# Head 0's loads split by sequence and issued while the projection still runs

### What does this kernel compute?

```python
qx = split_head(x @ Wq.T)
kx = split_head(x @ Wk.T)
vx = split_head(x @ Wv.T)
...
srel = srel_skew(jnp.einsum('bhnd,hmd->bhnm', qx, ex))
inv_dim = 1.0 / np.sqrt(d / NH)
qk = (jnp.einsum('bhnd,bhmd->bhnm', qx, kx) + srel) * inv_dim
mask = 1000000000.0 * jnp.triu(jnp.ones((n, n), dtype=x.dtype), 1)
atten = jax.nn.softmax(qk - mask, axis=-1)
out = jnp.einsum('bhnm,bhmd->bhnd', atten, vx).transpose(0, 2, 1, 3).reshape(b, n, d)
```

### What does the change do?

- `qk` and `kpt` get a slot for each of the four sequences, and ScalarE's three waits before it writes them go. `xn` and `xnT` are laid into buffers of the attention (`pt[3]`, `pt[2]`).
- For sequences 0 to 2 the three terms of the queries are stored by one DMA, after the last term is done, in place of three.
- Three of the four sequences of head 0's float32 queries are loaded inside `project`, ahead of sequence 3's stores; the fourth follows once it is stored.
- Head 0's key and query parts are loaded in two halves, even and odd sequences, inside `project`: the odd keys from SyncE's queue, the rest from ScalarE's.
- The 13 weight loads of `mix` are issued in `attend`, behind head 1's loads.

```diff
+        self.ready, self.even_in = [sem(f"b_head_in{i}") for i in range(HP)], sem("b_first_head_even_sequences_in")
+        self.early_in = sem("b_first_head_queries_in_but_last")
...
+def load_keys(engine, k_parts, a, h, i, js, done):
+
+    kp_h, row = k_parts.rearrange("s h i d j n -> h s i d j n"), 0
+    for part, count in enumerate(Q_PARTS_WITH):
+        rows = slice(row, row + count * 2 * HD)
+        row += count * 2 * HD
+        engine.dma_start(a.ks[i][rows, js.start:js.stop, :],
+                         bass.AP(k_parts.tensor, kp_h[h][part, 0:1, 0:1, js.start:js.start + 1, 0:1].offset,
+                                 [[0, count], [2 * N, 2 * HD], [1, (js.stop - js.start) * N]])).then_inc(done, 16)
+
+
+def load_query_parts(engine, q_parts, a, h, i, js, done):
+
+    qp_h, row = q_parts.rearrange("s i (h d) j n -> h s i d j n", d=HD), 0
+    for part, count in enumerate(Q_PARTS_WITH):
+        rows = slice(row, row + count * 2 * HD)
+        row += count * 2 * HD
+        engine.dma_start(a.qs[i][rows, js.start:js.stop, :],
+                         bass.AP(q_parts.tensor, qp_h[h][0, 0:1, 0:1, js.start:js.start + 1, 0:1].offset,
+                                 [[P * 4 * N, count * 2], [4 * N, HD], [1, (js.stop - js.start) * 2 * N]])).then_inc(done, 16)
+
+
+def load_row_of_queries(sp, q_late, a, r, lo, hi):
+
+    rows = q_late.rearrange("(h d) b n -> h d b n", d=HD)[0]
+    return sp.dma_start(a.qr[0][:, r, lo:hi], bass.AP(q_late.tensor, rows[0:1, r:r + 1, lo:lo + 1].offset, [[0, QB], [NB * (N + 1), HD], [1, hi - lo]]))
...
@@ -233,13 +264,13 @@
         wq_sb, wk_sb, wv_sb = tmp("wq_sb", [P, D]), tmp("wk_sb", [P, D]), tmp("wv_sb", [P, D])
         stats, mv = tmp("stats", [P, NB * NT, 6]), tmp("mv", [P, NB * NT, 2])
         sd, rs = tmp("sd", [P, NB * NT]), tmp("rs", [P, NB * NT])
-        xn = tmp("xn", [P, NB * NT, D])
-        xnT = tmp("xnT", [P, RING, N])
-        qk = tmp("qk", [P, 2, RING, N])
+        xn = a.pt[3][:, :, :, :].rearrange("p j r m -> p (j r) m")
+        xnT = a.pt[2][:, 0:RING, :, :].rearrange("p j r m -> p j (r m)")
+        qk = tmp("qk", [P, 2, NB, N])
         rest = tmp("rest", [P, 2, RING, N])
 
         qpt = tmp("qpt", [P, NB, 3, N // QB, 2, QB], bf16)
...
@@ -247,10 +278,10 @@
 
             if i == 0:
                 return qpt[:, b, s, :, b // 2, :]
-            return kpt[:, s, b % RING, :]
+            return kpt[:, s, b, :]
 
         def rows(buffer, i, b):
-            flat = buffer[:, i, b % RING, :]
+            flat = buffer[:, i, b % buffer.shape[2], :]
             return flat.rearrange("p (k a) -> p k a", a=QB) if i == 0 else flat
 
         w_in_, x_in = sem("a_weights_in"), [sem(f"a_x_in{b}") for b in range(NB)]
@@ -265,7 +296,8 @@
         zero_stored = sem("a_zero_stored")
         late_stored = [sem(f"a_float_queries_stored{b}") for b in range(NB)]
         stored = [sem(f"a_stored{b}") for b in range(NB)]
-        STORES = 2 * 3
+        STORES = [1 + 3, 1 + 3, 1 + 3, 2 * 3]
+        EVEN, ODD = slice(0, 1), slice(1, 2)
 
         with nc.Block() as block:
             @block.sync
@@ -280,25 +312,33 @@
                 sp.dma_start(q_late[:, :, 0:1], zero[:, :].unsqueeze(2), allow_slow_non_contiguous=True).then_inc(zero_stored, 16)
                 for h in range(HP):
                     load_relative(sp, relx, a, h, h).then_inc(rel_in, 16)
-                for dst, src in weights:
-                    sp.dma_start(dst, src).then_inc(w_ok, 16)
                 for b in range(NB):
                     sp.wait_ge(qk_copied, 2 * b + 1)
-                    sp.dma_start(ql[place(b)][:, 1:N + 1], qk[:, 0, b % RING, :]).then_inc(late_stored[b], 16)
+                    sp.dma_start(ql[place(b)][:, 1:N + 1], qk[:, 0, b, :]).then_inc(late_stored[b], 16)
+                    if b < NB - 1:
+                        sp.wait_ge(low_ok, 2 * b + 1)
+                        sp.dma_start(qp3[b % 2, b // 2], qpt[:, b, :, :, :, :].rearrange("p s k c a -> p s (k c a)")).then_inc(stored[b], 16)
+                        sp.wait_ge(low_ok, 2 * b + 2)
+                        for s in range(3):
+                            sp.dma_start(kp[b % 2, b // 2, s], kpt[:, s, b, :]).then_inc(stored[b], 16)
+                        continue
+                    sp.wait_ge(rel_in, 16 * HP)
+                    sp.wait_ge(zero_stored, 16)
+                    for e in range(NB - 1):
+                        sp.wait_ge(late_stored[e], 16)
+                    for r in range(NB - 1):
+                        load_row_of_queries(sp, q_late, a, r, 0, N).then_inc(a.early_in, 16)
                     for s, part_ok in enumerate((hi_ok, mid_ok, low_ok)):
                         sp.wait_ge(part_ok, 2 * b + 1)
                         sp.dma_start(qp[b % 2, b // 2, s], qpt[:, b, s, :, :, :].rearrange("p k c a -> p (k c a)")).then_inc(stored[b], 16)
                         sp.wait_ge(part_ok, 2 * b + 2)
-                        sp.dma_start(kp[b % 2, b // 2, s], kpt[:, s, b % RING, :]).then_inc(stored[b], 16)
-                sp.wait_ge(rel_in, 16 * HP)
-                sp.wait_ge(zero_stored, 16)
-                for b in range(NB):
-                    sp.wait_ge(late_stored[b], 16)
-
-                for k in range(2):
-                    load_queries(sp, q_late, a, 0, 0, k).then_inc(a.q_in[0][k], 16)
-                for b in range(NB):
-                    sp.wait_ge(stored[b], 16 * STORES)
+                        sp.dma_start(kp[b % 2, b // 2, s], kpt[:, s, b, :]).then_inc(stored[b], 16)
+                sp.wait_ge(late_stored[NB - 1], 16)
+                for k, (lo, hi) in enumerate(((0, FIRST * QB), (FIRST * QB, N))):
+                    load_row_of_queries(sp, q_late, a, NB - 1, lo, hi).then_inc(a.q_in[0][k], 16)
+                for b in (1, 3):
+                    sp.wait_ge(stored[b], 16 * STORES[b])
+                load_keys(sp, k_parts, a, 0, 0, ODD, a.ready[0])
 
             @block.gpsimd
             def _(pool):
...
@@ -370,14 +410,10 @@
                     nc.scalar.activation(xnT[:, b % RING, :], bank[b % RING][:, :], ACT.Copy).then_inc(tc_ok, 1)
                     if b == 0:
                         deviation(NB - 1)
-                    if b >= RING:
-                        act.wait_ge(late_stored[b - RING], 16)
-                        act.wait_ge(stored[b - RING], 16 * STORES)
-                        act.wait_ge(low_ok, 2 * (b - RING) + 2)
                     for i in range(2):
                         act.wait_ge(qk_ok, 2 * b + i + 1)
 
-                        nc.scalar.activation(qk[:, i, b % RING, :], bank[2 + b % RING * 3 + i][:, :], ACT.Copy,
+                        nc.scalar.activation(qk[:, i, b, :], bank[2 + b % RING * 3 + i][:, :], ACT.Copy,
                                              scale=float(HD) ** -0.5 if i == 0 else 1.0).then_inc(qk_copied, 1)
                     for i in range(2):
                         act.wait_ge(qk_copied, 2 * b + i + 1)
@@ -385,6 +421,13 @@
                     act.wait_ge(v_ok, b + 1)
                     nc.scalar.activation(v_all[:, b * NT:(b + 1) * NT, :], bank[4 + b % RING * 3][:, :].rearrange("p (t d) -> p t d", t=NT),
                                          ACT.Copy).then_inc(v_copied, 1)
+                for b in (0, 2):
+                    act.wait_ge(stored[b], 16 * STORES[b])
+                load_keys(act, k_parts, a, 0, 0, EVEN, a.even_in)
+                load_query_parts(act, q_parts, a, 0, 0, EVEN, a.even_in)
+                for b in (1, 3):
+                    act.wait_ge(stored[b], 16 * STORES[b])
+                load_query_parts(act, q_parts, a, 0, 0, ODD, a.ready[0])
 
             @block.tensor
             def _(pe):
...
@@ -482,25 +522,19 @@
         return m >= 0 and not (isinstance(it, int) and it == PASSES - 1 and m >= STEPS)
 
     def load_parts(sp, h, i):
-
-        row = 0
-        for part, count in enumerate(Q_PARTS_WITH):
-            rows = slice(row, row + count * 2 * HD)
-            row += count * 2 * HD
-            sp.dma_start(ks[i][rows, :, :], bass.AP(k_parts.tensor, kp_h[h][part, 0:1, 0:1, 0:1, 0:1].offset,
-                                                    [[0, count], [2 * N, 2 * HD], [1, 2 * N]])).then_inc(ready[i], 16)
-            sp.dma_start(qs[i][rows, :, :], bass.AP(q_parts.tensor, qp_h[h][0, 0:1, 0:1, 0:1, 0:1].offset,
-                                                    [[P * 4 * N, count * 2], [4 * N, HD], [1, 4 * N]])).then_inc(ready[i], 16)
+        load_keys(sp, k_parts, a, h, i, slice(0, 2), ready[i])
+        load_query_parts(sp, q_parts, a, h, i, slice(0, 2), ready[i])
 
     with nc.Block() as block:
         @block.sync
         def _(sp):
 
-            for i in range(HP):
-                if i:
-                    for k in range(2):
-                        load_queries(sp, q_late, a, i, i, k).then_inc(q_in[i][k], 16)
+            for i in range(1, HP):
+                for k in range(2):
```

(27 more changed lines are left out.)

### What does the profiler show before the change?

How to read it: one execution, slowest core, us unless ns; L and a number is a source line. 1 busy time by engine, 2 the same in 40 slices (tenths; PEclk the granted TensorE clock), 3 DMA queues, 4 the chain that set the end, 5 groups by cost and what they waited for, 6 DMA issues and landing times. The chain is left out here.

```text
span 627.1 us, 20784 instructions
## 1 busy us (share of the span) xinstructions
PE 527.9 (84%) x7916; PEld 346.2 (55%) x7916; DVE 448.8 (72%) x1671; ACT 342.1 (55%) x739; POOL 194.0 (31%) x169
## 2 busy tenths in 40 slices
PE   3525999999999999999997696879969968789695
PEld 2313666666666666666664653446645435456462
DVE  6522777777677777777775458888867788889767
ACT  2522666666667666666665522777721525687323
POOL 4016232333332222333300513026812430068322
PEclk9966999999999999999999787999988989999969
DMA  7974433344444433344400800010000100100001
GB/s 205 271 221 128 102 95 93 91 114 122 122 116 109 111 90 100 87 120 122 122 5 2 247 6 0 1 33 8 3 2 1 33 1 1 25 15 4 1 2 34
DMA packets 40302, 46.50 MB, mean 74 GB/s; under 512 B 7104, under 2 KB 31936, under 8 KB 40256
## 3 DMA queue, kind: packets, MB, share of 16 engines
q1 hardware_dynamic: 40256, 45.88, 27.7%
HBM read 38.66 MB, written 7.21 MB: 73 GB/s over the span
## 5 line engine op out<-in xcount | busy, mean ns | idle before, releaser
L680 PE MATMUL psum<-rel,qd 128*32 128x256 f32 (+9 forms) x2048 | 126.3, 348 | 19.0 <-DMA qs<-q_parts 18.7
L518 POOL TENSOR_TENSOR qd<-qr,cst 128x512 f32<-128x512 f32 (+1 forms) x32 | 76.2, 2381 | 185.5 <-DMA qr<-q_late 164.7
L720 PE MATMUL psum<-cst,pr 128*128 128x128 f32 x640 | 98.3, 284 | 0.4 <-ACT pr L625 0.4
L634 ACT ACTIVATE pt<-psum 128x128 f32<-128x128 f32 (+3 forms) x128 | 55.7, 435 | 70.1 <-PE psum L720 67.1
L720 PEld LDWEIGHTS psum<-cst,pr 128*128 128x128 f32 x640 | 67.7, 140 | 27.9 <-issue 24.2
L583 DVE COPY pt<-psum 128x128 f32<-128x128 f32 (+3 forms) x128 | 62.4, 487 | 19.6 <-PE psum L720 18.6
L577 DVE TENSOR_REDUCE negm<-psum 128x1 f32<-128x32 f32 (+9 forms) x160 | 52.6, 340 | 32.8 <-PE psum L699 23.6
L680 PEld LDWEIGHTS psum<-rel,qd 128*32 128x32 f32 x2048 | 45.7, 111 | 49.0 <-issue 19.1
L693 PE MATMUL psum<-ks,qs 96*32 96x32 bf16 (+15 forms) x1024 | 68.8, 283 | 0.0
L625 ACT ACTIVATE pr<-pr,negm 128x352 f32<-128x352 f32 (+2 forms) x96 | 59.1, 647 | 8.6 <-DVE negm L565 8.5
L628 ACT ACTIVATE pr<-psum,negm 128x32 f32<-128x32 f32 (+9 forms) x160 | 56.0, 404 | 13.7 <-DVE negm L577 12.9
(11 more groups left out here) (189 smaller groups left out, 886.0 us busy)
## 6 DMA issues: line engine op xcount, KB each, us to landing
qr<-q_late SPq DMA_DIRECT2D x16, 768.0 KB, 6.7
rel<-in_relx SPq DMA_DIRECT2D x16, 272.0 KB, 6.8
qr<-q_late SPq DMA_DIRECT2D x16, 256.0 KB, 4.1
q_parts<-qpt SPq DMA_DIRECT2D x12, 256.0 KB, 4.7
qs<-q_parts SPq DMA_DIRECT2D x16, 192.0 KB
cum_l<-in_head_sel SPq DMA_DIRECT2D x8, 384.0 KB, 7.4
qs<-q_parts SPq DMA_DIRECT2D x16, 128.0 KB
k_parts<-kpt SPq DMA_DIRECT2D x12, 128.0 KB, 5.0
```

The source lines that it names most:

```text
L518: nc.gpsimd.tensor_tensor(qd[i][:, blocks, :].rearrange("p k (b a) -> p b k a", a=QB), qr[i][:, :, :].rearrange("p b (k a) -> p b k a", a= ...
L634: nc.scalar.activation(pt[t][:, :, r, :], t_bank[m % T_BANKS][:, 0:(t + 1) * P].rearrange("p (j m) -> p j m", m=P), ACT.Copy).then_inc(ev[ ...
L680: last = nc.tensor.matmul(to[row:row + 32, 0:hi - lo], qd[i][:, first // QB, 32 * c:32 * c + 32], rel[i][:, N - first + lo:N - first + hi] ...
L720: last = nc.tensor.transpose(t_bank[m % T_BANKS][:, j * P:(j + 1) * P], pr[n][:, j * P:(j + 1) * P], ident)
```

### How long did it take before?

| what | before |
|---|---|
| median of 3 runs (lowest, highest) | 628.63 us (623.13, 629.12) |
| the profiled execution: its own time, its span | 628.88 us, 627.1 us |
| mean granted TensorE clock | 0.939 |
| PE, DVE, ACT, POOL busy, share of the span | 84%, 72%, 55%, 31% |
| first matmul of the attention | 54.03 us from the start |
| PE busy from 40 to 55 us | 0.97 us |
| PE busy from 70 to 130 us | 58.7 of 60 us |

### Did it help?

New time over old: 0.9924, so faster.

The changed kernel takes 623.06 us (median of 20 runs, 621.23 to 629.44); the kernel before, timed beside it, 628.59 us (median of 20, 623.13 to 632.96). The ratio is 0.9924, 95% interval 0.9900 to 0.9949: 0.76% or 4.8 us faster (the two medians differ by 5.5 us). The profiled execution of the kernel after took 629.44 us, the slowest of its twenty, with a span of 627.5 us; so its stages are read, not its end.

What follows compares the result with a forecast made beforehand. Bound by DMA latency and traffic, not an engine: 4.5 us from the ring and 4.5 us from the loads, less 1 us, begin the attention at about 46 us; 628.6 - 8 = 620.6 us, range 616 to 625.

Steps and rivals of the forecast that it cites:

- the sum: Begin of the attention: 54.0 - 4.5 (ring) - 4.5 (loads) = 45 us, with 1 us taken off the gain: about 46 us.
- the ring: Projection, two-sequence buffers: undisturbed steps of 4.68 us copy sequence 3's keys at 29.3, not 33.82 us, giving back 4.5 us.
- the 87% share up to 40 us: DMA engines 87% busy with 240 GB/s before the attention, so the last stores can't all follow the engines.
- The wait of 4.34 us for a store: Projection: a wait counted within the 4.5 us that the ring's change gives back.
- The step of the loads: Head 0's loads, first issue (41.05 us) to first matmul: 8 to 9 us left of 13.0 us, 4 to 5 us less.
- Nearly in full: From the attention's begin on, TensorE is almost always busy, so an earlier begin should reach the end nearly in full.
- The forecast's rival for slower: Early query loads delay sequence 3's stores, weights collide with heads 1 and 2: 629 us or more; over 1% slower: 0.05.

### Why was the prediction right or wrong?

The forecast of 620.6 us, with a range of 616 to 625 us, held the measured 623.06 us, and faster was right. But the gain was forecast as 8.0 us and measured as 4.8 us (ratio 0.9924, 0.9900 to 0.9949); faster by over 1% had been given 0.68, and the 0.76% lie in the band within 1%, which had 0.27. The begin of the attention was put at 46 us and came at 51.99, 49.21 and 51.46 us in three traces, the first two of the kernel after and the third of it without GpSimd's addition of the output bias to x. The range held because it left room for a gain of half the size, and not because the terms of the sum came true.

- **The main cause of the gain is the earlier begin of the attention.** In three traces each (the kernel, the kernel again, the kernel without the addition) the begin moved from 54.03, 56.63 and 55.55 us to the three numbers above, by 4.5 us in the mean. With the addition left out of both kernels they still differ by 2.6 us in the medians (626.65 and 624.04 us). The last stage, the mixer, starts 3.0 us earlier in the mean of the same traces and is as long as it was (280.4 and 280.6 us). This is read from traces, and not from a run that moves the begin and nothing else: with four slots alone and with the weights moved alone the attention began 2.6 and 4.6 us earlier than the mean before, and neither was faster (ratios 1.0007 and 1.0015); both traces have a predicated copy held up, as told below (1.41 and 3.75 us for 0.23).
- **Which part of the change moves the begin is not shown, and the parts do not add up.** With the four slots alone the attention began at 52.77 us, with the weights moved alone at 50.82 us, with all of the change but the weights' move at 51.28 us (48.71 us without the addition), and with the whole change at 50.89 us in the mean. The new loads of head 0 (the split, the second queue, the early queries) were never run alone.
- **The step that failed is the ring (the buffers for two sequences), mis-sized: 4.5 us were to come back from two more slots.** The engines did finish 4.2 us earlier. But with the four slots alone the kernel before took 626.6 us, ratio 1.0007 (0.9974 to 1.0039), so that they are worth 1.6 us at the most by this interval: the last store went out 4.1 us earlier, while head 0's parts were asked for only 1.1 us earlier and the begin came 1.3 us earlier than in the first trace before (2.0 and 2.6 us earlier than the mean of the three). The DMA engines were full there from 12 to 36 us (share 1.04, 1.08, 1.06). The forecast had seen the 87% share up to 40 us and took 1 us off for it. The wait of 4.34 us for a store that the forecast counted here also vanished with two slots, when the weights were moved alone (sequence 3's keys copied at 29.28 us), so either more slots or less traffic removes it.
- **The step of the loads held in size only where the loads were issued late.** The forecast had put 8 to 9 us from the issue that follows the last stores to the first matmul, in place of 13.0 us. It was 6.6 us in the mean after and 13.5 us before, but this issue came at 44.31 us in the mean and not at the 36.5 us (41.05 less 4.5) on which the sum rests. With sequence 3's stores put ahead of the early query loads, the odd keys were asked for at 39.55 us, the first matmul stayed at 51.87 us, 12.3 us later, and the time at 621.7 us (622.0 us for the unchanged kernel in that session). So asking earlier did not bring the begin earlier, and SyncE's order was not the reason for the miss.
- **"Nearly in full" was too much.** From the begin to head 0's first wide tile (over 320 keys, where VectorE first runs a predicated copy) it took 10.03, 10.21 and 9.08 us before, and 9.75, 12.24 and 10.70 us after, 1.1 us more in the mean. TensorE is at the lower of its two levels (clock 0.50) from 44 to 52 us in both kernels, and in the first trace before still until past 58 us; an earlier begin is in part more work at 1.2 GHz. So 3.4 of the 4.5 us reach that tile.
- **What the forecast did not see at all is a collision of GpSimd and VectorE.** The addition of the output bias to x takes GpSimd 4.5 us and waits for the last of the weights, which the change moved. A predicated copy of VectorE (0.23 us alone) that begins inside it ends 0.1 us after it, whatever its length: 1.08 us before, 2.22 us with the weights put back in the kernel after, 3.75 us with the weights moved alone, where from head 0's first wide tile to head 1's it takes 5.0 us more. In the two traces after, one addition came late (71.68 us) and the other began 0.18 us behind the third copy (66.99 against 66.81 us), so the addition held up no copy in them. So the weights' move alone gains nothing (ratio 1.0015) though it begins the attention early, and taking it back loses the gain (1.0001) though the begin stays. Without the addition the weights' place makes no difference in the kernel after: 0.9912 with them at the start, 0.9911 with them behind head 1's loads. There the traffic of the weights did not matter; in the kernel before it did, for the begin.
- **The forecast's rival for slower** had the weights collide with the loads of heads 1 and 2. The DMA engines were busy from 55 to 70 us (share 0.65 for 0.09), and TensorE had no wait of over 1 us in that stretch in either trace after. The weights' cost came through the addition that waits for them.

The Trainium skill, "SBUF — State Buffer", section "Who interferes with whom", says that a VectorE instruction with two SBUF inputs contends with a GpSimd instruction that reads SBUF, and that one of them is blocked entirely until the other ends. The traces agree: the predicated copy reads its mask and its data from SBUF, and in six traces it ended 0.09 to 0.10 us after the addition (65.14 for 65.05, 67.62 for 67.53, 63.89 for 63.80, 63.46 for 63.36, 71.13 for 71.04, 69.88 for 69.78 us).

The executions differ mostly in the mixer: the same instructions took 277.70 us at a clock of 0.94 and 284.43 us at 0.90 in two traces of the same kernel. That spread (621.23 to 629.44 us over 20 runs) is as large as the gain, and a single profile would have shown none (spans 627.1 and 627.5 us).

Open stay which part of the change begins the attention earlier, what the last loads wait for once the stores have landed, and how much of the measured gain is the addition's new place: 1.4 us by the difference of ratios (0.76% less 0.54%), with intervals of 0.25% and more on each. The kernel after may be hit in some executions and not in others: in the second trace an addition 0.2 us earlier would have caught the third copy, and with the stores put first it did begin at 66.51 us, the copy took 3.61 us, and that execution took 627.12 us where the median is 621.74 us. How often this happens was not counted.

### What carries over to other kernels?

Before buffers are added to take away a wait for a store, read the DMA share of that stretch: where it was at 1, the engines finished 4.2 us earlier and the loads behind the stores only 1 to 2 us, while taking 1.5 MB of other loads out of the stretch removed the wait with no buffer added. When a load is moved, follow what waits for it: here a GpSimd instruction of 4.5 us moved with the weights, and its place over VectorE's predicated copies cost up to 5 us, as much as the move itself had gained at the begin. Place such a long GpSimd instruction where VectorE has none of these, and not where a landing happens to put it.

### What was not expected of the hardware?

- A predicated copy of 128x64 elements, 0.23 us alone, took up to 3.75 us, always to about 0.1 us after the end of the GpSimd instruction it fell on. It also happened with the spreading of the queries: in the first trace after one took 0.92 us, from 80.09 to 81.01 us, and the spreading ended at 80.90 us.
- TensorE then stood still, and was granted the lower clock for part of the next stretch: after a wait of 2.6 us the clock was 0.72 in the mean from 72 to 78 us with the weights moved alone, and after one of 2.4 us the same with the stores put first.
- The begin of the attention varies by 2.6 us between two traces of the kernel before (54.03, 56.63 us) and by 2.8 us between two of the kernel after, with the same program.
- With no instruction added and no load moved, the same stores needed longer to land when issued earlier: from the last store's issue to the next load it was 2.8 us before (38.23 to 41.05) and 5.8 us with four slots alone (34.10 to 39.92), where the DMA share from 28 to 36 us was 1.06 and not 0.77.
